# Cross-attention scores as 32-bit matmuls in four row tiles, keys and queries unsplit on chip

## Chip, core and metric

One core of one Trainium2 chip runs the whole program in one launch. The metric is the device time of that launch in microseconds (us), the median of the runs shown. TensorE is called PE (its weight loads PEld), VectorE DVE, ScalarE ACT, GpSimd POOL and SyncE SP.

## What is computed

A small Perceiver block on two batches of 512 tokens of 512 numbers, three layers with a residual each. The first, cross-attention to 8192 context rows of 384 numbers with 16 heads of 32 dimensions, fills three quarters of the time and is the one that is changed:

```python
def _L0_xattn_ref(x, context, context_mask, Wq, Wk, Wv, Wo):
    scale = hd ** (-0.5)                                   # hd = 32
    q = (x @ Wq).reshape(B, N, HEADS, hd).transpose(0, 2, 1, 3)
    k = (context @ Wk).reshape(B, M, HEADS, hd).transpose(0, 2, 1, 3)
    v = (context @ Wv).reshape(B, M, HEADS, hd).transpose(0, 2, 1, 3)
    scores = jnp.einsum('bhid,bhjd->bhij', q, k) * scale
    scores = jnp.where(context_mask[:, None, None, :], scores, max_neg)
    attn = jax.nn.softmax(scores, axis=-1)
    out = jnp.einsum('bhij,bhjd->bhid', attn, v)
    return out.transpose(0, 2, 1, 3).reshape(B, N, DIM) @ Wo

x = x + _L0_xattn_ref(_layernorm(x), ctx_768, mask, Wq, Wk, Wv, Wo)
x = x + _L0_attn_ref(_layernorm(x), ...)    # causal self-attention with amplitudes and phases
x = x + _L0_ffn_ref(_layernorm(x), ...)     # 16 experts, the best two of each token
```

## The kernel before

The program is written by hand, engine by engine; each engine runs its instructions in the order written, and semaphores (`e.wait_ge`, `then_inc`) join them. After a prologue (layer norm, queries of both batches, keys and values of the first context block, a bound on the scores) comes one loop of 512 steps (`STEPS`). Step i belongs to batch i // 256, context block kb = i // 16 (512 rows of context), head group g = i // 4 % 4 (four heads of 32) and chunk ch = i % 4 (128 context rows).

A step on PE (L1451 to L1485) is:
- Scores, L1464: four heads, each 128 context rows by 512 tokens. Keys and queries are held as two 16-bit halves, high and low; `kst` and `qst` stack the halves of a head's 32 dimensions on 128 partitions, so that one contraction over 128 partitions sums all products of the halves. The 128 context rows go in four column tiles of 32, so a step has 16 matmuls of 128 x 32. They write banks 0 to 3 of `ps` in two halves of two heads; `sc` counts the halves.
- A third of a unit behind each of three halves of every two steps, L1116 and L1113: a unit is a quarter of the keys (u < 4) or of the values (u > 3) of the next context block, nine products of 16-bit halves in four column tiles, 36 matmuls. Units alternate between banks 6 and 7 (`bank`).
- Behind each odd step the values of the two steps before, L1217: four heads as four column tiles, 32-bit, summed over the four chunks in bank 4 or 5.

ACT takes the exponential of each score half into `pt`, a ring of six halves (L1733), copies each finished unit out (L1549 for keys, L1553 for values, after odd steps) and makes the high halves of the context (L1741). DVE adds the probabilities into `dacc` for the denominators (L1881, `adds`), drains a group's values into `oacc` (L1892, `drain`), and makes the low halves of keys (L1824, `k_low`) and context (L2203). SP stores each key unit to memory and loads it back twice to stack the halves (`k_move`, L918 to L925); the queries go the same way (`q_store`, `q_load`).

At the end of a batch (`SIDE`) PE sums `dacc` over its partitions (`finish`, L1192), DVE divides, and PE projects four tiles (`project`, L1201), in steps 246 to 278 for batch 0. In the last 16 steps, which have no units, half of the denominators are summed on PE (`ON_PE`, L1222). After the loop come the self-attention (its scores, L1346, are 32-bit matmuls in two row tiles of 64; its values, L1361 and L1365, are in column tiles of 32) and the experts.

In the prologue PE makes a bound from one score chunk of each head group (L1177), with the queries of batch 1 between (L1153); DVE reduces it (L1855) and splits these queries (L1832, L1834).

Of the kernel before, what the change touches and what calls it, by code (L numbers as in the profile page):

```python
# [16 lines left out]
WS = 64.0  # L17
CS = 16.0
# [17 lines left out]
KEYS_DONE = 16 * 32  # L36
PROJECTED = ("kw0", "kw1", "kw2", "kw3", "qw0", "qw1", "qw2", "qw3")
PROJECTED_FROM = (16 * 32,) * 4 + (32,) * 4
# [327 lines left out]
def bank_users():  # L366


    number, empties = {}, []

    def user(what, name, value):
        number[what] = len(empties)
        empties.append((name, value))

    def unit(kb, u):
        place = FIRST_KEYS.index(u) if kb == 0 and u < 4 else u
        user((kb, u), *(("klo", 4 * kb + place + 1) if u < 4 else ("vev", 4 * kb + u - 3)))

    for u in (0, 1, 4, 5, 6, 7):
        unit(0, u)  # L380
    for i in range(STEPS):
        if i % 2 == 0 and i // 16 < 31:
            unit(i // 16 + 1, i % 16 // 2)
        if i in SIDE and SIDE[i][1]:
            user(SIDE[i], "okr", 4 + SIDE[i][2] + 1)
    user(("finish", 1, 3), "okr", 8)
    user("flag", "flag", 1)
    for t in range(4):
        user(("project", 1, t), "x2", 5 + t)
    return number, empties  # L390


SIDE = {246 + 4 * g: ("finish", 0, g) for g in range(4)}
SIDE |= {266 + 4 * t: ("project", 0, t) for t in range(4)}
SIDE |= {502 + 4 * g: ("finish", 1, g) for g in range(3)}
BANK_OF, EMPTIED = bank_users()
BESIDE = {what: i // 4 for i, what in SIDE.items() if what[1] == 0}


def beside_bank(what):  # L400

    return 4 + (BESIDE[what] + 1) % 2
MOMENTS = (298, 330, 362, 394)
ROOTED = 426
ON_PE = [i for i in range(STEPS - 16, STEPS) if i % 4 > 1]


def unit_bank(kb, u):

    return 4 + u % 2 if kb == 0 and u in (2, 3) else 6 + BANK_OF[kb, u] % 2  # L410
# [285 lines left out]
def before_in(bank, j):  # L696
# [7 lines left out]
 pool dve act hi0 chi lo0 wsplit split var root norm n1 xt xTc qry qlo unit khi klo vev maxs max1 bias esl  # L704
# [7 lines left out]
def build(nc, A, out):  # L712
    ctx = ExitStack()
    with ctx:
# [8 lines left out]
        kscr = nc.dram_tensor("kscr", [2, 4, 128, 2, 512], F16).ap()  # L723
        qscr = nc.dram_tensor("qscr", [8, 128, 2, 512], F16).ap()
# [35 lines left out]
        qst = sb("qst", [128, 16, 512], F16, s1)  # L760
        kst = sb("kst", [128, 2, 16, 512], F16, s1)
# [6 lines left out]
        khl = wf_[:, 9216:10240].bitcast(F16).rearrange("p (a b c) -> p a b c", a=2, b=2)  # L768
# [9 lines left out]
        kx = sb("kx", [128, 2, 2, 512], F16, s0)  # L778
        qhl = wo.rearrange("p a b -> p (a b)").bitcast(F16).rearrange("p (a b c) -> p a b c", a=4, b=2)
# [4 lines left out]
        pt = sb("pt", [128, 6, 2, 512], F32, s1)  # L784
# [45 lines left out]

        def halves(kb, u):
            return kx[:, u - 2] if kb == 0 and u > 1 else khl[:, u % 2]
# [48 lines left out]
        def sp(e):  # L881
# [7 lines left out]
            def q_load(b, g):  # L889
                e.wait_ge(S[f"qw{g}"], 16 * (b + 1))  # L890
                if b:
                    e.wait_ge(S["sc"], 2 * (16 * 15 + 4 * g + 3) + 2)
                for j2 in range(2):
                    for t in range(2):
                        e.dma_start(qst[64 * j2 + t:64 * j2 + 64:2, 4 * g:4 * g + 4, :],
                                    qscr[4 * b + g, :, j2, :].rearrange("(h r) k -> r h k", h=4)
                                    ).then_inc(S[f"qx{g}"], 16)

            def q_store(b, g):
                e.wait_ge(S["qlo"], 4 * b + g + 1)  # L900
                e.dma_start(qscr[4 * b + g], qhl[:, g]).then_inc(S[f"qw{g}"], 16)

            def k_store(g):
                e.wait_ge(S["klo"], FIRST_KEYS.index(g) + 1)
                e.dma_start(kscr[0, g], halves(0, g)).then_inc(S[f"kw{g}"], 16)

            def k_load(g):
                e.wait_ge(S[f"kw{g}"], 16)
                for half, name in ((0, "kr"), (64, "ku")):
                    e.dma_start(kst[half:half + 64, 0, 4 * g:4 * g + 4, :],  # L910
                                kscr[0, g].rearrange("(h r) t k -> (r t) h k", h=4)).then_inc(S[f"{name}{g}"], 16)

            def k_move(kb, g):
                j = kb % 2
                e.wait_ge(S["klo"], 4 * kb + g + 1)
                if kb > 1:
                    e.wait_ge(S[f"kr{g}"], 16 * (kb - 1))
                e.dma_start(kscr[j, g], khl[:, g % 2]).then_inc(S[f"kw{g}"], 16)  # L918
                e.wait_ge(S[f"kw{g}"], 16 * (kb + 1))
                if kb > 1:  # L920
                    e.wait_ge(S["sc"], 2 * (16 * (kb - 2) + 4 * g + 3) + 2)
                e.dma_start(kst[0:64, j, 4 * g:4 * g + 4, :],
                            kscr[j, g].rearrange("(h r) t k -> (r t) h k", h=4)).then_inc(S[f"kr{g}"], 16)
                e.wait_ge(S[f"kr{g}"], 16 * (kb + 1))
                e.dma_start(kst[64:128, j, 4 * g:4 * g + 4, :],  # L925
                            kst[0:64, j, 4 * g:4 * g + 4, :]).then_inc(S[f"ku{g}"], 16)

# [8 lines left out]
            for g in FIRST_KEYS:  # L936
                k_store(g)
            for g in FIRST_KEYS:
                k_load(g)
            q_store(0, 0)  # L940
            q_store(0, 1)
            q_load(0, 0)
            q_store(0, 2)
            q_load(0, 1)
            q_store(0, 3)
            q_load(0, 2)
            q_load(0, 3)
            for g in range(4):
                q_store(1, g)
            e.dma_start(esl[:], A["sls"].partition_broadcast(128)).then_inc(S["late"], 16)  # L950
            e.dma_start(wr[:], A["router"].rearrange("(k p) n -> p k n", p=128)).then_inc(S["late"], 16)
            for g in range(4):
                e.wait_ge(S[f"qw{g}"], 32)
            e.dma_start(wo, A["wo"].rearrange("(k p) n -> p k n", p=128)).then_inc(S["late"], 16)
            e.wait_ge(S["bias"], 2)
            for i in range(STEPS):
                kb, g, ch = i // 16, i // 4 % 4, i % 4
# [5 lines left out]
                if i == 496:  # L963
                    e.wait_ge(S["unit"], 256)
                    e.wait_ge(S["split"], 31)
                    for x in range(4):
                        e.wait_ge(S[f"kw{x}"], 16 * 32)
                    for w, n in enumerate(("wqa", "wka", "wqp", "wkp", "wv2")):
                        e.dma_start(wsm[:, w], A[n].rearrange("(k p) n -> p k n", p=128)).then_inc(S["ws"], 16)
                if ch == 3 and kb == 15:  # L970
                    q_load(1, g)
                u = i % 16 // 2
                if i % 2 and u < 4 and kb < 31:
                    k_move(kb + 1, u)
# [118 lines left out]
        def pe(e):  # L1093
            def bank(what):
                k = BANK_OF[what]
                if k > 1:
                    e.wait_ge(S[EMPTIED[k - 2][0]], EMPTIED[k - 2][1])
                return 6 + k % 2

            def beside(what):  # L1100
                e.wait_ge(S["oac"], BESIDE[what])
                return beside_bank(what)
# [1193 lines left out]
```

## Time and profile before

| what | value |
|---|---|
| median of 3 runs | 1919.81 us (1919.7 to 1920.45) |
| span of the profiled execution | 1915.6 us |
| loop of 512 steps, first to last score | 64.4 to 1485.9 us |
| PE, DVE, ACT busy, share of the span | 96%, 89%, 76% |

The profile is one execution. A group of rows names a line, an engine, an operation, out and in tiles and the shape; a shape such as 128*32 says how many rows and columns of the PE array an instruction uses. A 32-bit matmul of the program leaves two records on PE. Ends of matmuls are modelled, so the distance from start to start tells more than a duration. In a timeline, equal neighbours are merged: the start is that of the first, the duration reaches to the modelled end of the last.

### The profile page before, as it was taken

The page shows a single profiled execution, that of the slowest core. Times are in us where ns is not written, and L with a number is a line of the kernel's source. Part 1 is how long each engine was busy: PE and PEld are TensorE (multiplying, and loading weights), DVE is VectorE, ACT ScalarE, POOL GpSimd, SP SyncE. Part 2 cuts the span into 40 slices and gives each one's busy share as a digit, 9 for nine tenths or more (in the row PEclk, how much of TensorE's full clock was granted, in tenths as well). Part 3 has the DMA queues.
Part 4 walks back from the last instruction along what each step waited for, and adds up shares of the span by engine and source line. Part 5 has one row for each costly group of instructions (what it writes and reads, how often), then busy time and mean ns, then how long its engine had stood idle before and what let it go on. Part 6 is the DMA issues. An engine that isn't in the chain of part 4 may idle for free.

```text
span 1915.6 us, 56880 instructions
## 1 busy us (share of the span) xinstructions
PE 1841.6 (96%) x24652; PEld 812.1 (42%) x24652; DVE 1706.8 (89%) x1530; ACT 1457.6 (76%) x1660; POOL 45.9 (2%) x57
## 2 busy tenths in 40 slices
PE   8999999999999998999999999999998989998895
PEld 4444444444444443334444444444442445556431
DVE  6899999999999999979999999999998588788655
ACT  2699999999988987869998888989987465555121
POOL 2000000000000000000000000000000000001103
PEclk9999999999999999999999999999999999999998
DMA  8333333333333333322333333333333000005795
GB/s 262 119 95 100 105 98 101 106 106 106 101 95 98 99 84 101 111 68 78 90 101 84 84 90 90 96 90 96 89 79 122 24 1 1 2 1 207 245 307 165
DMA packets 113773, 196.21 MB, mean 102 GB/s; under 512 B 10352, under 2 KB 64624, under 8 KB 113520
## 3 DMA queue, kind: packets, MB, share of 16 engines
q1 hardware_dynamic: 110528, 183.33, 32.6%
q0 software_dynamic: 2560, 8.39, 1.3%
q8 instruction: 199, 3.26, 0.7%
q10 hardware_dynamic: 432, 0.79, 0.1%
q14 instruction: 54, 0.44, 0.1%
HBM read 109.63 MB, written 50.33 MB: 84 GB/s over the span
## 4 chain that ended last, share of the span: by engine, by line
PE 40%; DVE 40%; issue 15%; ACT 3%; DMA 1%; POOL 1%; DVEq 0%; POOLq 0%; SPq 0%; ACTq 0%
DVE dacc L1881 31%; PE ps L1217 8%; PE ps L1464 7%; PE ps L1116 4%; PE ps L1113 4%; PE ps L1306 3%; PE ps L1244 2%; DVE wsm L1824 2%; DVE wsm L2203 2%; PE ps L1346 2%; PE ps L1201 2%; PE ps L1269 2%; PE ps L1153 1%; PE ps L1301 1%; PE ps L1315 1%
## 5 line engine op out<-in xcount | busy, mean ns | idle before, releaser
L1733 ACT ACTIVATE pt<-ps,bias 128x1024 f32<-128x1024 f32 x1024 | 1096.9, 1114 | 182.0 <-PE ps L1464 99.2
L1881 DVE TENSOR_TENSOR dacc<-dacc,pt 128x2048 f32<-128x2048 f32 x496 | 1135.0, 2288 | 42.9 <-ACT pt L1733 16.2
L1464 PE MATMUL ps<-qst,kst 128*32 128x512 f16 x8192 | 620.7, 380 | 12.1 <-ACT pt L1733 10.1
L1217 PE MATMUL ps<-pt,vt 128*32 128x512 f32 x4096 | 485.1, 592 | 0.0
L1464 PEld LDWEIGHTS ps<-qst,kst 128*32 128x32 f16 x8192 | 211.6, 97 | 367.1 <-issue 153.4
L1116 PE MATMUL ps<-wsm 128*32 128x512 f16 x4608 | 314.9, 380 | 0.0
L1113 PE MATMUL ps<-wsm 128*32 128x512 f16 x4464 | 305.7, 379 | 0.0
L1217 PEld LDWEIGHTS ps<-pt,vt 128*32 128x32 f32 x4096 | 123.9, 110 | 211.0 <-issue 145.7
L1116 PEld LDWEIGHTS ps<-wsm 128*32 128x32 f16 x4608 | 125.4, 97 | 125.7 <-issue 3.2
L1113 PEld LDWEIGHTS ps<-wsm 128*32 128x32 f16 x4464 | 120.8, 97 | 121.0 <-issue 2.0
L1824 DVE SCALAR_TENSOR_TENSOR wsm<-ps,wsm 128x512 f16<-128x512 f32 x126 | 86.0, 683 | 8.1 <-ACT wsm L1549 8.0
L1892 DVE TENSOR_TENSOR oacc<-ps,oacc 128x512 f32<-128x512 f32 x120 | 82.1, 684 | 1.8 <-PE ps L1222 1.4
L1553 ACT ACTIVATE vt<-ps 128x512 f32<-128x512 f32 x128 | 77.0, 602 | 3.9 <-PE ps L1116 3.9
L1549 ACT ACTIVATE wsm<-ps 128x512 f16<-128x512 f32 x126 | 75.1, 597 | 0.0
L2203 DVE SCALAR_TENSOR_TENSOR wsm<-wsm 128x512 f16<-128x512 f32 x90 | 61.5, 683 | 0.0
L1741 ACT ACTIVATE wsm<-wsm 128x512 f16<-128x512 f32 x90 | 56.0, 622 | 0.0
L1062 POOL DMA_INDIRECT xbuf<-xn,diu x13 | 13.1, 1006 | 1731.8 <-DVE diu L2152 1728.4
L1692 ACT ACTIVATE pT<-ps 128x768 f32<-128x768 f32 (+1 forms) x32 | 28.9, 917 | 30.4 <-PE ps L1346 30.3
L1306 PE MATMUL ps<-wsm,xT 128*128 128x512 f16 x216 | 50.7, 380 | 1.1 <-DVE negs L2086 0.8
L1346 PE MATMUL ps<-QT,KT 64*128 64x128 f32 x640 | 47.8, 286 | 3.6 <-ACT pT L1692 3.6
L1346 PEld LDWEIGHTS ps<-QT,KT 64*128 64x128 f32 x640 | 39.4, 187 | 20.4 <-issue 20.4
L2249 DVE COPY hT<-ps 128x256 f32<-128x256 f32 x16 | 6.8, 425 | 42.2 <-PE ps L1255 41.9
(229 smaller groups left out, 1231.2 us busy)
## 6 DMA issues: line engine op xcount, KB each, us to landing
kst<-kscr SPq DMA_DIRECT2D x132, 256.0 KB, 3.5
kscr<-wsm SPq DMA_DIRECT2D x126, 256.0 KB, 3.5
kst<-kst SPq DMA_DIRECT2D x124, 256.0 KB, 3.4
wsm<-in_ctx SPq DMA_DIRECT2D x31, 768.0 KB, 5.3
wx<-in_gate SPq DMA_DIRECT2D x10, 512.0 KB, 8.2
wx<-in_fc SPq DMA_DIRECT2D x10, 512.0 KB, 9.5
wx<-in_proj SPq DMA_DIRECT2D x10, 512.0 KB, 9.2
qst<-qscr SPq DMA_DIRECT2D x32, 128.0 KB, 3.2
```

What stands on the lines that cost most here:

```text
L1113: p = e.matmul(ps[r:r + 32, at, :], wk[:, wi, c, f:f + 32], chl[:, j, ci_, c, :], start=n == 0, stop=n == 8)
L1116: p = e.matmul(ps[r:r + 32, at, :], chl[:, j, ci_, c, f:f + 32], wv[:, wi, c, :], start=n == 0, stop=n == 8)
L1217: p = e.matmul(ps[32 * h:32 * h + 32, 4 + n % 2, :], vt[:, kb % 2, ch, c:c + 32], pt[:, (2 * i + h // 2) % 6, h % 2, :], start=ch == 0, st ...
L1306: p = e.matmul(ps[:, b0 + n, :], xhl[:, t % 2, xi, c * 128:c * 128 + 128], whl[w0 + n][:, wi, c, :], start=m == 0, stop=m == 11)
L1346: m = e.matmul(ps[:, bk + h, o:o + 128], KT[64 * h:64 * h + 64, hp + j, c:c + 128], QT[64 * h:64 * h + 64, t % 3, hp + j, :], start=True, ...
L1464: p = e.matmul(ps[r:r + 32, 2 * half + h2, :], kst[:, kb % 2, h, ch * 128 + r:ch * 128 + r + 32], qst[:, h, :], start=True, stop=True)
L1553: e.activation(vt[:, j, u - 4, :], ps[:, at, :], ACT.Copy, scale=1.0 / (WS * CS)).then_inc(S["vev"], 1)
L1733: e.activation(pt[:, (2 * i + half) % 6], ps[:, 2 * half:2 * half + 2, :], ACT.Exp, bias=bias[:, 4 * kb + ch:4 * kb + ch + 1], scale=SCORE ...
L1824: e.scalar_tensor_tensor(out=hl[:, 1], in0=ps[:, at, :], scalar=KS / (WS * CS), in1=hl[:, 0], op0=ALU.mult, op1=ALU.subtract).then_inc(S[" ...
L1881: e.tensor_tensor(own_heads, own_heads, probs, ALU.add).then_inc(S["add"], 1)
L1892: e.tensor_tensor(oacc[:, g, :], ps[:, 4 + n % 2, :], oacc[:, g, :], ALU.add).then_inc(S["oac"], 1)
L2203: low = e.scalar_tensor_tensor(out=chl[:, j, 1, c], in0=craw[:, j, c], scalar=CS, in1=chl[:, j, 0, c], op0=ALU.mult, op1=ALU.subtract)
```

## The change

Keys and queries are kept as 32-bit numbers on chip: `kst` is [128, 2, 4, 512] and `qst` [128, 2, 4, 512] in 32 bits, written by the copy out of the unit's bank (ACT) and by one scaling of the queries (DVE). The low halves of keys and queries (`k_low`, the second operation of `queries`) and all stores and loads of keys and queries on SP are gone. A head's 32 dimensions lie on 32 partitions, so the four heads of a group are four row tiles of 32 x 128, one matmul each. Scores use six banks in turn, three pairs (`score_at`, `pair_of`); values have bank 6 alone, units bank 7 alone. The ring `pt` has ten halves. PE's order for steps 2k and 2k + 1 is scores, values of the two steps before, scores, one whole unit. The denominators and projections of batch 0 move to steps 254 to 283, each in place of that turn's values, which follow a turn later. The bound of the prologue uses the same row tiles.

```diff
-        qst = sb("qst", [128, 16, 512], F16, s1)
-        kst = sb("kst", [128, 2, 16, 512], F16, s1)
+        qst = sb("qst", [128, 2, 4, 512], F32, s1)
+        kst = sb("kst", [128, 2, 4, 512], F32, s1)
...
-        pt = sb("pt", [128, 6, 2, 512], F32, s1)
+        pt = sb("pt", [128, RING, 2, 512], F32, s1)
...
+def pair_of(e):
+    return (e + 2) % 3
+def score_at(i, h):
+    return 2 * pair_of(2 * i + h // 2) + h % 2
+def unit_bank(kb, u):
+    return 7 if kb else (6, 7, 4, 5, 6, 7, 6, 7)[u]
...
+SIDE = {127 + 2 * g: ("finish", 0, g) for g in range(4)}
+SIDE |= {135 + 2 * t: ("project", 0, t) for t in range(4)}
...
             def values(i):
-                if ch == 0 and n > 1:
-                    e.wait_ge(S["oac"], n - 1)
...
+                elif ch == 0:
+                    e.wait_ge(S["oac"], n)
...
-                    p = e.matmul(ps[32 * h:32 * h + 32, 4 + n % 2, :], vt[:, kb % 2, ch, c:c + 32],
+                    p = e.matmul(ps[32 * h:32 * h + 32, 6, :], vt[:, kb % 2, ch, c:c + 32],
...
+            def scores(i):
+                b, kb, g, ch = i // 256, i // 16, i // 4 % 4, i % 4
+                if ch == 0:
+                    e.wait_ge(S["klo"], max(key_place(kb, x) for x in range(g + 1)))
+                if i:
+                    e.wait_ge(S["ex"], 2 * i - 1)
+                for r in range(4):
+                    p = e.matmul(ps[:, score_at(i, r), :], kst[32 * r:32 * r + 32, kb % 2, g, ch * 128:ch * 128 + 128],
+                                 qst[32 * r:32 * r + 32, b, g, :], start=True, stop=True)
+                    if r % 2:
+                        p.then_inc(S["sc"], 1)
...
-            for i in range(STEPS):
...
-                for half in range(2):
-                    if i:
-                        e.wait_ge(S["ex"], 2 * i - 1 + half)
-                    for h2 in range(2):
-                        h = 4 * g + 2 * half + h2
-                        for r in range(0, 128, 32):
-                            p = e.matmul(ps[r:r + 32, 2 * half + h2, :],
-                                         kst[:, kb % 2, h, ch * 128 + r:ch * 128 + r + 32], qst[:, h, :], start=True,
-                                         stop=True)
-                    p.then_inc(S["sc"], 1)
...
+            for k in range(STEPS // 2):
+                scores(2 * k)
+                what, b, x = SIDE.get(k, ("", 0, 0))
+                if what:
+                    e.wait_ge(S["oac"], (k - 1) // 2)
+                if what == "finish":
+                    finish(b, x)
+                elif what == "project":
+                    project(b, x, 6)
+                for i in VALUES[k]:
+                    values(i)
+                scores(2 * k + 1)
+                if 0 < k < 248:
+                    whole(k // 8 + 1, k % 8)
...
-                    e.activation(halves(kb, u)[:, 0], ps[:, at, :], ACT.Copy, scale=KS / (WS * CS)).then_inc(S["khi"], 1)
+                    e.activation(kst[:, j, u], ps[:, at, :], ACT.Copy, scale=KS / (WS * CS)).then_inc(S["klo"], 1)
...
-                    if i > 2:
-                        e.wait_ge(S["av"], i - 2)
-                        e.wait_ge(S["add"], added(i - 3))
+                    if i > 4:
+                        e.wait_ge(S["av"], i - 4)
+                        e.wait_ge(S["add"], added(i - 5))
...
-                e.tensor_scalar(qhl[:, g, 0], ps[:, 4 + i % 2, :], KS, None, ALU.mult).then_inc(S["dve"], 1)
-                e.wait_ge(S["dve"], own.up())
-                e.scalar_tensor_tensor(out=qhl[:, g, 1], in0=ps[:, 4 + i % 2, :], scalar=KS, in1=qhl[:, g, 0],
-                                       op0=ALU.mult, op1=ALU.subtract).then_inc(S["qlo"], 1)
+                e.tensor_scalar(qst[:, b, g], ps[:, 4 + i % 2, :], KS, None, ALU.mult).then_inc(S["qlo"], 1)
...
-                if i % 2 and i % 16 < 8 and kb < 31:
-                    k_low(kb + 1, i % 16 // 2)
```

## Rows read from the trace of the kernel before

**Rows 1.** The page: busy time by engine, and one costly group.

```profile
PE 1841.6 (96%) x24652; PEld 812.1 (42%) x24652; DVE 1706.8 (89%) x1530; ACT 1457.6 (76%) x1660; POOL 45.9 (2%) x57
...
L2203 DVE SCALAR_TENSOR_TENSOR wsm<-wsm 128x512 f16<-128x512 f32 x90 | 61.5, 683 | 0.0
```

**Rows 2.** Windows, score line alone: stretch, PE busy (count), PEld busy (count), clock, DMA, GB/s.

```profile
100.00:700.00 600.00, 268.27 (x3544) 92.23 (x3544) 1.00 0.36 100
...
740.00:880.00 140.00, 50.75 (x656) 17.10 (x656) 0.99 0.31 87
880.00:1430.00 550.00, 245.10 (x3228) 84.11 (x3232) 1.00 0.33 90
```

**Rows 3.** Timeline of PE in the loop: start, duration, engine, line, operation, tiles, count.

```profile
700.78 1.89 PE L1217 MATMUL ps<-pt,vt 128*32 128x512 f32 x16
...
702.50 0.60 PE L1464 MATMUL ps<-qst,kst 128*32 128x512 f16 x8
...
702.93 0.82 PE L1116 MATMUL ps<-wsm 128*32 128x512 f16 x12
...
703.58 0.60 PE L1464 MATMUL ps<-qst,kst 128*32 128x512 f16 x8
```

**Rows 4.** Groups by form, 100 to 700 us: busy us, mean ns, idle before.

```profile
L1881 DVE TENSOR_TENSOR dacc<-dacc,pt 128x2048 f32<-128x2048 f32 x220 | 503.5, 2289 | 13.4 <-ACT pt L1733 0.6
L1733 ACT ACTIVATE pt<-ps,bias 128x1024 f32<-128x1024 f32 x443 | 475.3, 1114 | 54.1 <-DVE dacc L1881 32.1 <-PE ps L1464 20.9
...
L1824 DVE SCALAR_TENSOR_TENSOR wsm<-ps,wsm 128x512 f16<-128x512 f32 x56 | 38.2, 683 | 0.1
L1892 DVE TENSOR_TENSOR oacc<-ps,oacc 128x512 f32<-128x512 f32 x53 | 36.3, 684 | 0.0
L1549 ACT ACTIVATE wsm<-ps 128x512 f16<-128x512 f32 x56 | 33.3, 595 | 0.0
```

**Rows 5.** Windows, all lines: PE, PEld, DVE, ACT, POOL busy (count), clock, DMA.

```profile
100.00:700.00 600.00, 599.39 (x9308) 252.30 (x9304) 586.10 (x371) 545.86 (x596) 0.00 (x0) 1.00 0.36 100
```

**Rows 6.** Waits, 100 to 700 us: total us, times, longest.

```profile
ACT pt L1733 <- DVE dacc L1881: 32.1, 74, 0.8
```

**Rows 7.** Timeline of PE in the self-attention, where tile shapes follow each other.

```profile
1588.61 1.46 PE L1306 MATMUL ps<-wsp,xT 128*128 128x512 f16 x6
1590.00 1.16 PE L1346 MATMUL ps<-QT,KT 64*128 64x128 f32 x16
1591.09 0.66 PE L1315 MATMUL ps<-ident,qc 128*128 128x128 f32 x4
...
1599.60 0.64 PE L1361 MATMUL ps<-pT,sv 128*32 128x128 f32 x16
1600.06 0.40 PE L1365 MATMUL ps<-pr,ones 128*32 128x128 f32 x8
1600.39 0.94 PE L1346 MATMUL ps<-QT,KT 64*128 64x128 f32 x12
1601.26 1.06 PE L1431 MATMUL ps<-wr,aR 128*128 128x16 f32 x8
```

**Rows 8.** Timeline of weight loads there, two narrow windows: one load, then two.

```profile
1617.37 0.18 PEld L1346 LDWEIGHTS ps<-QT,KT 64*128 64x128 f32 x1 [0.23 <-issue]
...
1617.37 0.22 PEld L1346 LDWEIGHTS ps<-QT,KT 64*128 64x128 f32 x2 [0.23 <-issue]
```

**Rows 9.** Groups by form on PE, 740 to 880 us, the hand-over of batches.

```profile
L1201 PE MATMUL ps<-xn 128*128 128x512 f32 x32 | 18.0, 645 | 0.4 <-DVE oacc L1889 0.4
L1192 PE MATMUL ps<-dacc,ones 128*32 128x512 f32 x24 | 3.5, 658 | 4.3 <-DVE oacc L1892 4.3
```

**Rows 10.** Timeline of the prologue's end.

```profile
56.44 1.03 PE L1177 MATMUL ps<-qst,kst 128*128 128x512 f16 x4
...
57.30 3.60 PE L1153 MATMUL ps<-xT,wq 128*128 128x512 f32 x8
...
61.66 0.69 DVE L1834 SCALAR_TENSOR_TENSOR xn<-ps,xn 128x512 f16<-128x512 f32 x1
```

More of the change, by code:

```diff
@@ L393, with key_place @@
[L393 to L402, printed above, removed]
+def key_place(kb, u):
+    return 4 * kb + (FIRST_KEYS.index(u) if kb == 0 else u) + 1
+def pair_of(e):
+    return (e + 2) % 3
+def score_at(i, h):
+    return 2 * pair_of(2 * i + h // 2) + h % 2
@@ new lines, in unit_bank, with emptied_before, value_turns @@
+def unit_bank(kb, u):
+    return 7 if kb else (6, 7, 4, 5, 6, 7, 6, 7)[u]
+def emptied_before(kb, u):
+    if (kb, u) == (1, 0):
+        return "vev", 4
+    return ("klo", 4 * kb + u) if 0 < u < 5 else ("vev", 4 * kb + u - 4)
+SIDE = {127 + 2 * g: ("finish", 0, g) for g in range(4)}
+SIDE |= {135 + 2 * t: ("project", 0, t) for t in range(4)}
+CLOSING = {250 + 2 * g: g for g in range(3)}
+LAST_BANKS = (7, 6, 7, 6)
+LAST_EMPTIED = (("okr", 8), ("flag", 1), ("x2", 5), ("x2", 6))
+def value_turns():
+    turns, waiting = [], []
+    for k in range(STEPS // 2):
+        waiting += [2 * k - 2, 2 * k - 1] if k else []
+        turns.append([] if k in SIDE else waiting)
+        waiting = waiting if k in SIDE else []
+    return turns
@@ L1119, in unit, with free_unit, whole @@
                     p.then_inc(S["unit"], 1)
-            def whole(u):
-                unit(0, u, 0, 9, bank((0, u)))
+            def free_unit(kb, u):
+                if kb == 0:
+                    e.wait_ge(S["klo" if u < 6 else "vev"], (3, 4, 1, 2)[u - 4])
+                else:
+                    name, value = emptied_before(kb, u)
+                    e.wait_ge(S[name], value)
+            def whole(kb, u):
+                free_unit(kb, u)
+                unit(kb, u, 0, 9, unit_bank(kb, u))
             def first_keys():
@@ L1166, in pe @@
             for u in range(4, 8):
-                whole(u)
+                whole(0, u)
             turned(range(4, 8))
@@ L1170, in pe @@
             for g in range(4):
-                e.wait_ge(S[f"kr{g}"], 16)
-                e.wait_ge(S[f"ku{g}"], 16)
-                e.wait_ge(S[f"qx{g}"], 64)
+                e.wait_ge(S["klo"], 4)
+                e.wait_ge(S["qlo"], g + 1)
                 if g:
                     e.wait_ge(S["maxs"], g)
-                for h in range(4):
-                    p = e.matmul(ps[:, h, :], kst[:, 0, 4 * g + h, 0:128], qst[:, 4 * g + h, :], start=True, stop=True)
+                for r in range(4):
+                    p = e.matmul(ps[:, r, :], kst[32 * r:32 * r + 32, 0, g, 0:128], qst[32 * r:32 * r + 32, 0, g, :],
+                                 start=True, stop=True)
                 p.then_inc(S["max1"], 1)
                 queries(1, g)
-            at = bank((1, 0))
-            unit(1, 0, 0, 6, at)
+            free_unit(1, 0)
+            unit(1, 0, 0, 6, 7)
             e.wait_ge(S["maxs"], 5)
@@ L1485, in pe @@
-            values(STEPS - 3)
+            for k in range(STEPS // 2):
+                scores(2 * k)
+                what, b, x = SIDE.get(k, ("", 0, 0))
+                if what:
+                    e.wait_ge(S["oac"], (k - 1) // 2)
[8 more added lines that the diff above has]
+                    whole(k // 8 + 1, k % 8)
+                if k in CLOSING:
+                    finish(1, CLOSING[k])
@@ L1493, in pe @@
                 self_piece(ev)
-            at = bank("flag")
             e.wait_ge(S["flagm"], 1)
-            e.matmul(ps[0:1, at, 0:128], flg[:, 0:1], ident[:], start=True, stop=True).then_inc(S["flagm"], 1)
+            e.matmul(ps[0:1, 6, 0:128], flg[:, 0:1], ident[:], start=True, stop=True).then_inc(S["flagm"], 1)
             for ev in first["p23"][1:]:
@@ L2208, in dve @@
                     adds(i)
-                if i and i % 4 == 0:
-                    drain(i // 4 - 1)
-            drain(127)
+                if i % 4 == 3:
+                    drain(i // 4)
             sums(1, 3)
```

215 lines of the change are left out of this document (46 added, 169 removed).

## The prediction

> **What bounds the kernel now.** I read the page first: PE is busy 96% of the span, DVE 89%, ACT 76% [rows 1]. Such shares mix stages, so next I cut the 512-step loop out of the span. The windows of one score line count its matmuls, 16 a step: 3544 of them in 100 to 700 us are 221.5 steps, 2.709 us each; 3228 in 880 to 1430 us are 201.75 steps, 2.726 us each; together 2.717 us. Between them, 740 to 880 us, 41 steps take 140 us: at 2.717 us they would take 111.4, so the hand-over from batch 0 to batch 1 costs 28.6 us on top [rows 2].
>
> Then I ask which engine fills 2.717 us. A busy PE says little, so I count layers: four 32-column tiles run side by side, and a layer's price is the distance between starts. Eight 16-bit matmuls (two layers) go from 702.50 to 702.93, 0.43 us; twelve from 702.93 to 703.58, 0.65 us; sixteen 32-bit records (four layers; each 32-bit matmul leaves two records) from 700.78 to 702.50, 1.72 us [rows 3]. So a 16-bit layer is 0.216 us and a 32-bit layer 0.43 us. Two steps are 8 score layers (1.73 us), 9 layers of one context unit (1.94) and 4 value layers (1.72): 5.39 us, **2.695 us a step**. The reader is to see that this is 99% of the 2.717 us: between the three kinds of group nothing is lost, each starts where the last one's layers end. DVE is as close: 2.289 us for the add, a quarter each of a drain (0.684) and a key low half (0.683), 3/16 of a context low half (0.683, [rows 1]) are 2.76 us by durations; they overlap by about 0.08 us at each small one, as the stage's DVE busy time, 586.1 of 600 us, shows, which is 2.65 us a step. ACT has 545.9 of 600 us, 2.46 us a step [rows 4, 5]. PE and DVE bound the loop together, PE first. An edit that only frees DVE or the DMA queues can gain at most what separates 2.717 from 2.695: 494 x 0.022 = 11 us, and part of the hand-over.
>
> **The change, part by part.** The profiled execution's span is 1915.6 us; the median of the runs shown is 4.2 us above it. I sum against the span and add 4.2 at the end.
>
> **Score matmuls.** Sixteen 16-bit matmuls in 32-column tiles become four 32-bit ones in four tiles of 32 rows and 128 columns. If the four run side by side, that is 2 layers of 0.43 us, 0.86 us a step, what 4 layers of 0.216 us cost now: no gain and no loss. No row shows four row tiles. The nearest is the later self-attention, 32-bit in two tiles of 64 rows: 16 records take 1.09 us (1590.00 to 1591.09) and 12 take 0.87 (1600.39 to 1601.26); the 4 more are two layers more, 0.11 us a layer of 128 columns, the pace of a single tile for two matmuls [rows 7]. Two row tiles do run at once; I take four as well, and keep two at a time (0.86 us more a step) as a rival. The Trainium skill, "TensorE: Matmul & The Clock Gate", table in Part 3, gives 3.07 times for four row tiles of 512 columns instead of 4; by it the four would take 4 x 0.86 / 3.07 = 1.12 us, an estimate, 0.26 us more a step.
>
> **Changing the tile shape.** This is the term that decides. Now everything in the loop is 128 rows x 32 columns; after the change each step goes in and out of 32 x 128. Per two steps the order on PE is scores, two values, scores, one whole unit: two entries into row tiles, two ways out. The same self-attention rows change shape all the time, and start-to-start times show the price. Three groups [rows 7]: six 16-bit matmuls ahead of a change, 1588.61 to 1590.00, 1.39 us for 6 x 0.216 = 1.30: 0.10 over. 16 + 8 32-bit records in 32-column tiles ahead of a change, 1599.60 to 1600.39, 0.79 us for 6 layers of 0.11: 0.13 over. The 64-row groups, 0.87 for 6 layers and 1.09 for 8: 0.21 over, both times. Inside one shape nothing is over [rows 3]. The cause stands in the loads: within a shape a group's weights are loaded under the matmuls before it, after a change the first load waits for them and is itself waited for, 0.18 us for 128 columns of 32 bits [rows 8]. The Trainium skill, "TensorEngine Tiling (Array Packing)", Key Properties, says the same against this change: a change of tiling mode, not of the tile alone, drains the engine. The trace agrees at 0.10 to 0.21 us a change; leaving the change out gives rival (b).
>
> Four row tiles need four first loads. In the 64-row group the second load starts about 0.04 us after the first (one load alone ends after 0.18, two after 0.22) [rows 8]. So a row group here is 0.21 + 2 x 0.035 = 0.28 over. Lower bound 0.21, if more row tiles cost nothing (a gain is excluded: no group starts before the layers ahead of it end); upper bound 0.32, if each further load takes half of a 0.11 us layer, the steady pace of the two-tile loads. Two steps: 2 x 0.28 + 0.13 + 0.10 = 0.79 us (0.65 to 0.87), a step 0.395 us (0.325 to 0.435). I take the middle value, the row nearest in operation and type. PE per step becomes 2.695 + 0.395 = **3.09 us** (3.02 to 3.13).
>
> **What is removed.** DVE loses the key low half (0.683 us every fourth step) and the second operation of each query; SP loses all stores and loads of keys and queries; six score banks let scores(i) start once the first exponential of step i-1 is done, and the ring of ten lets ACT run two steps further ahead. ACT's waits for adds fall away, 32.1 us in 600 [rows 6]. None of it is late next: DVE at 2.50 (2.65 less a quarter of 0.6) and ACT at 2.46 us stay under 3.09. Gain on the path: nothing beyond what the period already says.
>
> **New waits.** Scores now wait as a whole for one exponential, with PE's values and units queued behind; a unit (1.94 us) or two values (1.72 us) lie between, longer than the exponential of 1.1 us it waits for, so the wait is covered; without that cover it would be about 0.5 us a step. One value bank instead of two: values(4n) wait for drain(n-1). Between the end of one group's values and the next group's lie scores, a unit and scores, some 4.2 us, against an add (2.29) and a drain (0.68): covered. One unit bank: the copy out (0.6 us) has the same 4 us. ACT's copy waits for a unit that ends about when its two exponentials do; PE doesn't wait for it.
>
> **Loop.** Steps 2 to 495, 494 of them: 494 x (0.395 - 0.022) = +184 us (150 to 204), the 0.022 being what a step has now beyond PE's own work.
>
> **Hand-over.** The four denominators (two 32-bit layers each) and four projections (8 records of 0.43 us each, not tiled) are 4 x 0.86 + 4 x 3.44 = 17.2 us of PE work that stays [rows 9]; of the 28.6 us, 11 are waits, 4.3 of them in one row [rows 9], and should shrink as DVE has slack; four more shape changes come in. I take -8 us (-11 to +3).
>
> **Prologue.** The four score maxima take 0.86 us each now (56.44 to 57.30) and 0.86 + 0.38 after, with a change on both sides: +1.5. The last query's second DVE operation, 0.69 us ahead of the bias, goes [rows 10]: -0.7. The DMA round trip was not waited for there. Together +1 us (-1 to +3). Tail of the last 16 steps and all later stages: 0; without units the scores there run from exponential to exponential, before and after.
>
> Sum: 184 - 8 + 1 = +177: span 2092.6, time **2097 us**, 9% slower. With the ends: 150 - 11 - 1 = +138 (2058) and 204 + 3 + 3 = +210 (2130).
>
> **Rivals.** (a) *The first loads are longer.* If each of the four row tiles' first load waits for the one before, a row group is 0.21 + 2 x 0.18 = 0.57 over, 0.29 us more a step: 512 x 0.29 = 148 more, 2245 us. Against it: two loads of two tiles do overlap [rows 8].
> (b) *The other side: the shape change costs nothing here.* Place: entry to and exit from the scores. If the row tiles' loads run ahead under the values and the units, as loads do within a shape, PE is 2.695 us a step: 494 x 0.022 = -11, the hand-over -8, prologue +1: -18, 1902 us. It decides once the four changes of two steps cost under 0.07 us together (0.022 x 2, and 7 us / 494 x 2). For it: nothing in the scores' operands is late. Against it: every change in the trace that I looked at is over by 0.10 or more [rows 7].
> (c) *The four tiles don't run four at once.* Two at a time: 512 x 0.86 = 440 more, 2537 us. Against it: the 64-row pair and the 32-column quads run at the full pace [rows 3, 7]. By the 3.07 of the Trainium skill ("TensorE: Matmul & The Clock Gate", Part 3) the time would lie between the forecast and this, 512 x 0.26 = 133 above the forecast, an estimate.
>
> **How the numbers follow.** Chances: forecast 0.82, (a) 0.06, (b) 0.06, (c) 0.06. The predicted time is the forecast's, 2097. Its bounds are 2058 to 2130; for the steady price of a fourth tile, seen nowhere, I widen to 2035 to 2165, which leaves out (b), (c) and the far end of (a). About 0.2% (4 us) can be told from no change. Faster 0.06 is (b); within 0.2% needs (b) with a few hundredths of a microsecond left, 0.01; slower 0.93.
>
> **What would show it.** In the profile after: steps at 3.09 us by the score line's count; start to start, a row-tiled score group of 8 records about 1.14 us (0.86 + 0.28), two values about 1.85, a unit about 2.04; score loads that begin only after the matmuls before have streamed; DVE busy near 82% in the loop and ACT waiting for scores. Wrong would be: score groups of 0.86 us (b), of 1.4 us (a), of 2 us (c), or steps longer than the PE groups' sum, which would put the loss on a wait that I called covered.

## Result, and the profile after

The changed kernel takes **2062.19 us** (median of 4 runs, 2060.25 to 2065.52) against 1919.76 us (4 runs, 1919.69 to 1920.45) of the kernel before: a ratio of 1.0745, 95% interval 1.0729 to 1.076. That is 142 us more; the forecast was 177 more (2097 us), the range 2035 to 2165.

The page of the changed kernel: busy time by engine, the chain that ended last by engine, and the groups that answer to those of before.

```profile
PE 1994.2 (97%) x20572; PEld 718.4 (35%) x20572; DVE 1638.3 (80%) x1394; ACT 1471.4 (71%) x1660; POOL 45.2 (2%) x57
...
PE 91%; DVE 4%; ACT 2%; DMA 1%; issue 1%; POOL 0%; POOLq 0%; SPq 0%; DVEq 0%; ACTq 0%
...
L1659 ACT ACTIVATE pt<-ps,bias 128x1024 f32<-128x1024 f32 x1024 | 1085.9, 1112 | 313.3 <-PE ps L1169 313.2
L1793 DVE TENSOR_TENSOR dacc<-dacc,pt 128x2048 f32<-128x2048 f32 x496 | 1135.0, 2288 | 169.7 <-ACT pt L1659 168.1
L1169 PE MATMUL ps<-qst,kst 32*128 32x512 f32 x4096 | 583.9, 640 | 9.1 <-ACT pt L1659 9.0
...
L1042 PE MATMUL ps<-wsm 128*32 128x512 f16 x4608 | 271.6, 380 | 0.0
L1039 PE MATMUL ps<-wsm 128*32 128x512 f16 x4464 | 263.8, 380 | 0.0
```

DVE has lost 68.5 us of work against [rows 1] and waits 168 us for ACT; ACT waits 313 us for PE's scores; PE is busy for nearly the whole span although it has 4080 records fewer. The two unit lines wait for nothing at all (0.0). So the rows point at PE, and at time that is neither a wait for another engine nor a matmul.

The windows of the same kernel: first all lines (PE, PEld, DVE, ACT, POOL busy with their counts, clock), then the score line alone, 8 records a step.

```profile
100.00:700.00 600.00, 600.00 (x6748) 189.76 (x6740) 503.52 (x287) 493.81 (x533) 0.00 (x0) 1.00 0.09 26
```

```profile
100.00:700.00 600.00, 226.24 (x1588) 62.16 (x1592) 1.00 0.09 26
800.00:960.00 160.00, 52.92 (x376) 14.37 (x368) 1.00 0.05 16
960.00:1530.00 570.00, 215.32 (x1512) 59.03 (x1512) 1.00 0.05 15
```

1588 / 8 = 198.5 steps in 600 us are 3.02 us a step, 1512 / 8 = 189 in 570 us the same; and starts of the score line far apart in the trace give 3.026 throughout (the period of the timeline below, 6.06 us for two steps, agrees), where [rows 2] gave 2.717. In 800 to 960 us, 47 steps take 160 us: 160 - 47 x 3.026 = 17.8 us for the hand-over, where it was 28.6 before; both come from counts of whole steps and are good to about 3 us. The granted clock is 1.00, its upper level of 2.4 GHz, in all stretches, as in [rows 5].

One period of PE in the timeline of the changed kernel:

```profile
699.56 1.14 PE L1169 MATMUL ps<-qst,kst 32*128 32x512 f32 x8
700.63 1.92 PE L1151 MATMUL ps<-pt,vt 128*32 128x512 f32 x16
702.49 1.14 PE L1169 MATMUL ps<-qst,kst 32*128 32x512 f32 x8
703.56 2.13 PE L1039 MATMUL ps<-wsm 128*32 128x512 f16 x36
705.62 1.14 PE L1169 MATMUL ps<-qst,kst 32*128 32x512 f32 x8
```

Start to start: scores 1.07 us (twice), values 1.86, a unit 2.06. The work in them is 0.86, 1.72 and 1.94 us [rows 3], so 0.21, 0.14, 0.21 and 0.12 us are over: 0.68 us in two steps. Here is where they lie, in the timeline of the weight loads of the same period, the last line from a window that ends just behind the first four loads:

```profile
700.63 0.16 PEld L1151 LDWEIGHTS ps<-pt,vt 128*32 128x32 f32 x8 [0.76 <-issue]
...
702.49 0.31 PEld L1169 LDWEIGHTS ps<-qst,kst 32*128 32x128 f32 x8 [0.84 <-ACT pt L1659]
703.56 1.63 PEld L1039 LDWEIGHTS ps<-wsm 128*32 128x32 f16 x36 [0.76 <-issue]
```

```profile
702.49 0.20 PEld L1169 LDWEIGHTS ps<-qst,kst 32*128 32x128 f32 x4 [0.84 <-ACT pt L1659]
```

At each change of shape the weight loads have been idle for 0.42 us (behind a unit) to 0.84 us and begin only with their own group; inside a group they run under the matmuls. The `ACT pt` named as what the score loads waited for is not what held them: the exponential that this group needs had ended by 701.86 us, 0.6 us earlier. The four first loads of a score group all end within 0.20 us; one alone takes 0.18 [rows 8].

### The profile page after: what moved, and what is told of

It is laid out like the page before. It is cut to its first block, busy times and chain, and to the rows that moved or that the text cites. A ratio compares the mean times of both kernels' runs of the same rounds, so it can differ in the third digit from the quotient of the medians.

```text
span 2058.5 us, 47771 instructions
## 1 busy us (share of the span) xinstructions
PE 1994.2 (97%) x20572; PEld 718.4 (35%) x20572; DVE 1638.3 (80%) x1394; ACT 1471.4 (71%) x1660; POOL 45.2 (2%) x57
## 4 chain that ended last, share of the span: by engine, by line
PE 91%; DVE 4%; ACT 2%; DMA 1%; issue 1%; POOL 0%; POOLq 0%; SPq 0%; DVEq 0%; ACTq 0%
PE ps L1169 27%; PE ps L1151 23%; PE ps L1042 13%; PE ps L1039 12%; PE ps L1254 3%; PE ps L1192 2%; PE ps L1295 1%; PE ps L1087 1%; PE ps L1134 1%; PE ps L1217 1%; PE ps L1249 1%; ACT pt L1659 1%; PE ps L1263 1%; PE ps L1310 1%; PE ps L1325 1%
## 5 line engine op out<-in xcount | busy, mean ns | idle before, releaser
L1659 ACT ACTIVATE pt<-ps,bias 128x1024 f32<-128x1024 f32 x1024 | 1085.9, 1112 | 313.3 <-PE ps L1169 313.2
L1169 PE MATMUL ps<-qst,kst 32*128 32x512 f32 x4096 | 583.9, 640 | 9.1 <-ACT pt L1659 9.0
L1151 PE MATMUL ps<-pt,vt 128*32 128x512 f32 x4096 | 491.6, 598 | 0.9 <-ACT pt L1659 0.9
L1169 PEld LDWEIGHTS ps<-qst,kst 32*128 32x128 f32 x4096 | 160.0, 182 | 335.8 <-ACT pt L1659 216.8
L1042 PE MATMUL ps<-wsm 128*32 128x512 f16 x4608 | 271.6, 380 | 0.0
L1039 PE MATMUL ps<-wsm 128*32 128x512 f16 x4464 | 263.8, 380 | 0.0
L1151 PEld LDWEIGHTS ps<-pt,vt 128*32 128x32 f32 x4096 | 107.6, 109 | 346.8 <-issue 340.9
L1042 PEld LDWEIGHTS ps<-wsm 128*32 128x32 f16 x4608 | 111.9, 96 | 192.7 <-issue 94.8
L1039 PEld LDWEIGHTS ps<-wsm 128*32 128x32 f16 x4464 | 108.0, 96 | 188.1 <-issue 94.1
L1474 ACT ACTIVATE kst<-ps 128x512 f32<-128x512 f32 x128 | 76.2, 598 | 0.0
L1192 PE MATMUL ps<-wx,xeT 128*64 128x512 f32 x160 | 43.3, 593 | 0.7 <-ACT xeT L1512 0.7
L1519 ACT ACTIVATE sg<-ps 128x256 f32<-128x256 f32 x16 | 6.1, 384 | 47.2 <-PE ps L1192 47.2
```

Source lines behind the costliest of these rows:

```text
L1039: p = e.matmul(ps[r:r + 32, at, :], wk[:, wi, c, f:f + 32], chl[:, j, ci_, c, :], start=n == 0, stop=n == 8)
L1042: p = e.matmul(ps[r:r + 32, at, :], chl[:, j, ci_, c, f:f + 32], wv[:, wi, c, :], start=n == 0, stop=n == 8)
L1151: p = e.matmul(ps[32 * h:32 * h + 32, 6, :], vt[:, kb % 2, ch, c:c + 32], pt[:, (2 * i + h // 2) % RING, h % 2, :], start=ch == 0, stop=ch ...
L1169: p = e.matmul(ps[:, score_at(i, r), :], kst[32 * r:32 * r + 32, kb % 2, g, ch * 128:ch * 128 + 128], qst[32 * r:32 * r + 32, b, g, :], st ...
L1192: p = e.matmul(ps[64 * c:64 * c + 64, 6 + s, :].rearrange("p (w n) -> p w n", w=2), xeT[:, s, k * 128 + 64 * c:k * 128 + 64 * c + 64], wei ...
L1474: e.activation(kst[:, j, u], ps[:, at, :], ACT.Copy, scale=KS / (WS * CS)).then_inc(S["klo"], 1)
```

## Experiments

The theory is that PE's time at each change of tile shape is the whole loss. The rivals are the new order with its single banks, and a row group that is slow throughout.

**The change of shape alone.** The kernel before, with a tiny matmul in a row tile ahead of each step's scores; then the same matmul in the shape of its neighbours. One run each, beside a median of 1919.29 us before. The two differ in the width of the load as well, 128 columns against 32; the run with sixteen narrow tiles, further down, pays the same for an entry with loads of 32 columns.

```diff
                 for half in range(2):
+                    if half == 0:
+                        e.matmul(ps[:, 0, 0:16], ones[0:32, 0:128], ones[0:32, 0:16], start=True, stop=True)
```

> The kernel before, with one tiny 32-bit matmul of 32 rows x 128 columns (16 columns of data, result overwritten by the scores) ahead of each step's scores: two changes of tile shape a step, nothing else. If a change of shape is what costs: 0.10 out of the 16-bit columns, 0.21 around the row group, 0.03 to 0.05 for the matmul itself, less the 0.02 of slack, about 0.33 us a step, 512 x 0.33 = +169: 2089 us (2070 to 2105). If the loss of the change came from its waits, its banks or its 32-bit scores instead: as the control with the same matmul in the old shape, under 1945 us.

```diff
+                        e.matmul(ps[0:32, 0, 0:16], ones[:, 0:32], ones[:, 0:16], start=True, stop=True)
```

> Control to the run above: the same tiny 32-bit matmul as 128 rows x 32 columns, the shape of all its neighbours. Expected by the theory of shape changes: the matmul alone, 0.02 to 0.05 us a step, 1925 to 1945 us. If any extra matmul or its 32-bit type costs a drain: near 2089 us as the run above.

Measured: 2116.21 us with the change of shape, 27 us above the expected 2089 and outside its range, and 1930.07 us without it, as expected. So 11 us are the price of the additional matmul, and 186 us that of its shape, 512 entries and exits. PE in the first of the two:

```profile
699.32 0.82 PE L1116 MATMUL ps<-wsm 128*32 128x512 f16 x12
700.07 0.39 PE L1462 MATMUL ps<-ones 32*128 32x16 f32 x2
700.39 0.62 PE L1466 MATMUL ps<-qst,kst 128*32 128x512 f16 x8
```

```profile
700.07 0.29 PEld L1462 LDWEIGHTS ps<-ones 32*128 32x128 f32 x2 [0.42 <-ACT pt L1735]
```

The unit's twelve take 0.75 us instead of 0.65 [rows 3], and the tiny group holds the engine for 0.32 us with 16 columns a pass: 0.42 us for one entry and one way out. 512 x (0.42 - 0.02), the 0.02 being slack of the step before, are 205 us; 197 were measured. Less the 0.02 us (11 us / 512) that the matmul costs in the neighbours' shape, the pair is 0.05 to 0.07 us dearer than the changed kernel's own pair (0.21 + 0.14 or 0.12). What differs in the rows is the second 32-bit record: in the tiny group it has no long pass of matmuls that hides its 128-column load (the two loads of the group take 0.29 us, where one takes 0.18); in the changed kernel the second four loads lie under 0.43 us of matmuls. That this is the whole difference was not tried apart.

**Two more changes in the changed kernel.** The same tiny matmul in the middle of each unit.

```diff
+                    if again is not None and n == 5 and r == 0:
+                        e.wait_ge(S["ex"], 2 * again - 2)
+                        e.matmul(ps[:, score_at(again, 0), 0:16], ones[0:32, 0:128], ones[0:32, 0:16], start=True,
+                                 stop=True)
```

> The changed kernel with the tiny row-tiled matmul in the middle of each unit (into a score bank whose wait is already over): six changes of shape in two steps instead of four. Theory: 0.33 us in two steps, 494 x 0.165 = +81 on 2062: 2143 us (2130 to 2155), linear in the number of changes. If PE's time in the changed kernel is hidden by other waits: 2062 to 2075 us.

Measured: 2166.86 us, 104.7 over the changed kernel, 0.42 us for each of 247 units and above the expected range. PE around one unit:

```profile
703.75 1.26 PE L1043 MATMUL ps<-wsm 128*32 128x512 f16 x20
704.94 0.39 PE L1038 MATMUL ps<-ones 32*128 32x16 f32 x2
705.26 1.05 PE L1043 MATMUL ps<-wsm 128*32 128x512 f16 x16
```

The first twenty take 1.19 us from start to start, 0.11 over their 1.08, and the tiny group again 0.32. PE is where every added change shows in full, and the price of a pair is that of the tiny matmul before, not the 0.33 expected.

**What an entry consists of.** The score matmuls in sixteen tiles of 32 x 32, whose loads are 32 columns wide.

```diff
-                    p = e.matmul(ps[:, score_at(i, r), :], kst[32 * r:32 * r + 32, kb % 2, g, ch * 128:ch * 128 + 128],
-                                 qst[32 * r:32 * r + 32, b, g, :], start=True, stop=True)
+                    for c in range(0, 128, 32):
+                        p = e.matmul(ps[c:c + 32, score_at(i, r), :],
+                                     kst[32 * r:32 * r + 32, kb % 2, g, ch * 128 + c:ch * 128 + c + 32],
+                                     qst[32 * r:32 * r + 32, b, g, :], start=True, stop=True)
```

> The changed kernel with each score matmul cut into four of 32 columns: sixteen tiles of 32 rows and 32 columns, the same results, the same row tiles at entry, but each load is 32 columns wide instead of 128. The question is what the 0.21 us that a group of row-tiled scores is over its matmuls' own 0.86 consists of. Load theory: most of it is the first 128-column load of 32 bits, which ends 0.18 us after its start where a 32-column load of 16 bits takes about 0.06; the entry falls by some 0.1 us, a group of scores from 1.07 us start to start to about 0.97, a step from 3.026 to about 2.93: some 2010 us (1990 to 2040). Drain theory: the entry is the emptying of the array and nothing of it is the load: within 0.5% of 2062. Issue theory: 32 records instead of 8 in a group take longer to issue than their 0.86 us last; then a step is longer, 2100 or more.

Measured: 2069.11 us (2068.44 to 2069.78), 1.0783 times the kernel before (1.0761 to 1.0804), 0.3% above the changed kernel. By the time alone the drain theory has it, and the other two missed. The trace tells more. A group of the page, the timeline of PE, and windows of the score line from 701.66 us on (behind the busy time of PE and of PEld the records that were running in the window; no matmul had ended yet):

```profile
L1170 PEld LDWEIGHTS ps<-qst,kst 32*32 32x32 f32 x16384 | 119.6, 103 | 336.3 <-ACT pt L1661 216.2
```

```profile
701.66 1.14 PE L1170 MATMUL ps<-qst,kst 32*32 32x512 f32 x32
702.73 2.13 PE L1039 MATMUL ps<-wsm 128*32 128x512 f16 x36
```

```profile
701.66:701.70 0.04, 0.04 (x7) 0.04 (x10) 1.00 0.00 0
701.70:701.74 0.04, 0.04 (x13) 0.04 (x22) 1.00 0.00 0
701.74:701.78 0.04, 0.04 (x16) 0.04 (x31) 1.00 0.00 0
```

And the moment at which the second records of the 32-bit matmuls begin to run, first in the changed kernel (first records from 702.49), then here (first records from 701.66):

```profile
702.49:703.02 0.53, 0.53 (x4) 0.31 (x8) 1.00 0.00 0
703.02:703.03 0.01, 0.01 (x6) 0.00 (x0) 1.00 0.00 0
```

```profile
702.10:702.11 0.01, 0.01 (x16) 0.00 (x0) 1.00 0.00 0
702.11:702.12 0.01, 0.01 (x18) 0.00 (x0) 1.00 0.00 0
```

A load takes 0.10 us instead of 0.18, and the second records follow the first after 0.45 us instead of 0.53: the 0.08 us of a shorter load are gained there in full, as the load theory had it. (Its 0.06 us for a 16-bit load of 32 columns was too short: the units' loads take 0.096 us on this run's page.) But sixteen tiles start one after another, 7 by 701.70, 13 by 701.74, 16 by 701.78, about 0.007 us apart, and the last starts some 0.10 us behind the first. 0.10 + 0.10 is what 0.18 + 3 x 0.007 is: the group takes 1.07 us again. So the 0.21 us of an entry are accounted for by one load in the open and the tiles' starts; both theories missed that a narrower load needs more tiles. That the emptying of the array has no part in it is not shown: no run enters row tiles with a load under 0.10 us, and this one changed load and starts together.

**Is it paid per entry or per round?** Each step's four score matmuls twice in a row.

```diff
-                for r in range(4):
+                for r in (0, 1, 2, 3, 4, 5, 6, 7):
+                    r, again = r % 4, r < 4
...
-                    if r % 2:
+                    if r % 2 and not again:
```

> The changed kernel with each step's four score matmuls issued twice in a row (the second writes the same values over the first). Theory: the four row tiles run four at a time and what is over is paid once an entry, so that a step grows by the matmuls' own time alone, 2 layers of 0.43 us = 0.86 us: 510 x 0.86 = +439, about 2500 us, and a group of scores takes 1.07 + 0.86 = 1.93 us from its start to the next group's. Rival: the 0.21 us lie on every round of four row tiles (each round's loads wait for the round before); a step then grows by 1.07 us, +546, about 2608 us, and a group takes 2.14 us.

Measured: 2501.34 us (one run), 439.2 more than the changed kernel, 0.858 us a step. PE in the timeline:

```profile
701.41 2.00 PE L1170 MATMUL ps<-qst,kst 32*128 32x512 f32 x16
703.35 1.92 PE L1151 MATMUL ps<-pt,vt 128*32 128x512 f32 x16
```

1.94 us instead of 1.07. Eight 32-bit records of 512 columns in four row tiles take 0.86 us, a quarter of what they would take one after another (8 x 0.43). So the tiles reach 4.0 times once they are entered, and what is over is paid once an entry; a single group with its entry reaches 3.44 / 1.07 = 3.2 times. The table in Part 3 of the Trainium skill's "TensorE: Matmul & The Clock Gate" gives 3.07 times for four row tiles of 512 columns. This run differs from it with the 4.0 times of a group that is already entered, and the measurement decides.

**The order and the banks alone.** The new order, six score banks, one bank each for values and units, with the 16-bit scores in 32-column tiles and the split keys of before.

```diff
             def scores(i):
...
+                    for r in range(0, 128, 32):
+                        p = e.matmul(ps[r:r + 32, score_at(i, h), :],
+                                     kst[:, kb % 2, 4 * g + h, ch * 128 + r:ch * 128 + r + 32], qst[:, 4 * g + h, :],
+                                     start=True, stop=True)
```

> The organisation of the change without its row tiles: PE's order (scores, two values, scores, a whole unit), six score banks, one bank for values and one for units, but 16-bit scores in 32-column tiles from keys and queries that are split and sent through memory as before; ring of six, hand-over in the units' bank. If the organisation is free and only the shape costs: PE's 2.695 us a step, at or just under the kernel before, 1900 to 1920 us. If the single banks, the whole units or the joint wait of both score halves cost: above 1950 us, up to 2062 if they are all of the loss.

Measured: 1955.35 us (1953.94 to 1956.84), ratio 1.0192 (1.0175 to 1.0209): 36 us slower, without one change of shape in the loop, so the organisation is not free by itself. The unit lines on the page of this run:

```profile
L1114 PE MATMUL ps<-wsm 128*32 128x512 f16 x4608 | 270.7, 379 | 18.9 <-DVE wsm L1830 17.2
...
L1111 PE MATMUL ps<-wsm 128*32 128x512 f16 x4464 | 263.0, 379 | 17.8 <-DVE wsm L1830 17.5
```

PE waits 36.7 us on these lines, 34.7 of them for the single unit bank, which DVE's key low half gives back late, behind an add and a drain. The changed kernel has no low half there, and its unit lines wait 0.0. So the same loss without that low half, in both kernels:

```diff
-                e.scalar_tensor_tensor(out=hl[:, 1], in0=ps[:, at, :], scalar=KS / (WS * CS),
-                                       in1=hl[:, 0], op0=ALU.mult, op1=ALU.subtract).then_inc(S["klo"], 1)
+                w = slice(0, 16) if kb else slice(0, 512)
+                e.scalar_tensor_tensor(out=hl[:, 1, w], in0=ps[:, at, w], scalar=KS / (WS * CS),
+                                       in1=hl[:, 0, w], op0=ALU.mult, op1=ALU.subtract).then_inc(S["klo"], 1)
```

> The organisation of the changed kernel (order of scores, values, scores and a whole unit; six score banks; one bank each for values and units) with the 16-bit scores in 32-column tiles, as in the run of the order alone that gave 1955 us, and with DVE's low half of the keys cut to 16 columns from the second key block on; it leaves the low halves of the keys out. Theory: the 36 us that the order alone lost are PE's waits for that low half, which frees the single unit bank late; with it gone the order costs nothing, PE works at its own 2.695 us a step, and the time is 1895 to 1915 us, the same as the kernel before without the low half, within 0.5%. Rival: the loss lies in the order itself or in the single banks; the time stays within 0.5% of 1955.

> The kernel before with DVE's low half of the keys cut from 512 columns to 16 from the second key block on; it leaves the low halves of the keys out, and all its PE work stays. DVE loses about 0.6 us of every fourth step's work, 0.15 us a step of 2.65. Theory that PE bounds the loop at 2.695 of 2.717 us a step: the gain is at most 494 x 0.022 = 11 us and a part of the hand-over's 11 us of waits: 1898 to 1918 us. Rival, that DVE bounds the loop with PE: 494 x 0.15 = 74 us less, down to about 1846.

Measured: 1916.61 us in the new order (1914.97 to 1918.45; ratio 0.9992, 0.9983 to 1.0002) and 1900.8 us in the old one (1900.58 to 1903.03; ratio 0.9909, 0.9892 to 0.9926). The first takes back 38.7 us, so the late low half was most of what the order lost. Not all: 1916.61 lies above its range (1895 to 1915) and 16 us above the run in the old order, where the theory had them within 0.5%. Like for like, the order costs 36 us with the low half and 16 without most of it. From the starts of the score lines, a step of the loop takes 2.721 us in the new order and 2.693 in the old one, 0.028 x 494 = 14 us. The waits, 100 to 700 us, show at least one reason: even the thin low half stands in DVE's queue behind the drain, and the units' weight loads wait 15 us for it, while PE's 221 steps there are 6 us longer in all.

```profile
PEld ps L1114 <- DVE wsm L1831: 7.5, 14, 0.5
PEld ps L1111 <- DVE wsm L1831: 7.5, 14, 0.5
```

The hand-over is longer as well: in 740 to 880 us the score lines count 632 / 16 = 39.5 steps in the new order and 677 / 16 = 42.3 in the old one, 7.6 us at 2.7 us a step. Its cause was not tried apart; in this run the hand-over also uses the units' bank. In the changed kernel the unit lines wait 0.0.

The old order without the low half runs at PE's own pace, in the windows of its score line:

```profile
100.00:700.00 600.00, 269.65 (x3564) 96.20 (x3568) 1.00 0.36 101
```

3564 / 16 = 222.75 steps in 600 us are 2.694 us, the 2.695 of the prediction. This relief of DVE thus gives the kernel before 17 us, 0.9%, and with PE at its own pace a greater one could only shorten the hand-over.

**A version for those 0.9%.** Nothing left out: ACT copies the key units out in 32 bits, and the idle POOL makes both halves from the copy, in 27 of the 31 blocks.

```diff
+            for kb in filter(by_pool, range(32)):
+                for u in range(4):
+                    e.wait_ge(S["khi"], 4 * kb + u + 1)
+                    e.tensor_copy(halves(kb, u)[:, 0], att[:, 2 + u % 2]).then_inc(S["pool"], 1)
+                    e.wait_ge(S["pool"], d.up())
+                    e.tensor_tensor(halves(kb, u)[:, 1], att[:, 2 + u % 2], halves(kb, u)[:, 0],
+                                    ALU.subtract).then_inc(S["klo"], 1)
```

> The kernel before with the split of the keys taken off DVE and nothing left out: in 27 of the 31 key blocks of the loop (all but the four around the hand-over) ACT copies the unit out in 32 bits, and POOL, idle until now, writes the high and the low halves from that copy. Theory: DVE loses 0.683 us of every fourth step in these blocks, PE's own 2.695 us a step become the period, and the time is that of the run with the thin low half, about 1901 us (1898 to 1907), 0.9% under the kernel before and the fastest of all. Rival: POOL's work on the same memory slows DVE's adds or ACT's copies while it runs (the add longer than 2.288 us in the trace); what DVE is rid of comes back as longer adds, and the time stays at 1915 or above.

Measured: 1958.61 us (1957.22 to 1959.87), ratio 1.0213 (1.0193 to 1.0233): slower by 40 us, the rival's side. The groups by form, 100 to 600 us:

```profile
L1896 DVE TENSOR_TENSOR dacc<-dacc,pt 128x2048 f32<-128x2048 f32 x176 | 442.2, 2512 | 13.5 <-ACT pt L1748 0.6 <-DVE dacc L1896 0.5
...
L1067 POOL TENSOR_TENSOR wsm<-xn,wsm 128x512 f16<-128x512 f32 x44 | 139.7, 3174 | 3.5
...
L1065 POOL CAST wsm<-xn 128x512 f16<-128x512 f32 x44 | 106.0, 2408 | 247.3 <-ACT xn L1563 247.2
L1907 DVE TENSOR_TENSOR oacc<-ps,oacc 128x512 f32<-128x512 f32 x43 | 29.2, 680 | 0.0
```

The add takes 2.51 us instead of 2.29 [rows 4], which costs DVE 0.22 us a step where the low half had cost 0.17; the drain, which reads one operand from `ps`, stays at 0.68. In the whole run the 259 adds with no POOL operation beside them take 2.29 us, the 173 wholly beside POOL's operations 2.66. The other DVE operation with two operands in SBUF, the context low half, hardly meets POOL (89 of 90 run apart from it), so its 0.68 us tell nothing. The Trainium skill, "SBUF — State Buffer", section "SBUF: two separate sides", says that a DVE operation with two inputs in SBUF and a GpSimd operation that reads SBUF take turns at one pair of ports, each for its whole instruction. The trace agrees in that the add is slowed and the drain is not; it differs in how much, as an add grows by 0.4 us on average and by 1.0 at most, while POOL's operations last 2.4 to 3.2.

The longer adds are not shown to be the whole 40 us. In this version a unit's bank still counts as free only when POOL's second operation has ended, though that no longer reads the bank, and PE waits for it on both unit lines, 11 of the 500 us:

```profile
PE ps L1126 <- POOL wsm L1067: 5.9, 19, 0.4
PE ps L1123 <- POOL wsm L1067: 5.4, 17, 0.4
```

A version without that wait was not run.

## Why the prediction was right, and where it was off

**Bound.** PE first, at 2.695 us a step: shown by the run without the key low half (2.694), and DVE's relief is worth 17 us, which fits 11 and a part of the hand-over.

**Four row tiles at once** (0.86 us a step, no gain and no loss): shown by the doubled scores, 0.858. Rival (c) is out.

**The change of shape is the loss:** shown by the pair of tiny matmuls, 186 us for 512 pairs against 11 without the shape, and by the rows. Rival (b), a free change, is out, and so is (a), loads one after the other: the four first loads end within 0.20 us, not 0.72.

**Its size was over, and this is the step that failed:** "2 x 0.035" for the first loads of the third and fourth tile. I had taken the 0.04 us between the two loads of the 64-row group as the price of each further tile. In the changed kernel four loads take 0.20 us together, about 0.007 each behind the first, so that a row group is 0.21 over, the lower bound, not 0.28. Why the two loads of the 64-row group lie further apart was not followed. The ways out were 0.14 and 0.12 where I had 0.13 and 0.10. In two steps 0.68 us instead of 0.79, a step 3.026 instead of 3.09: 494 x 0.064 = 32 of the 35 us by which the time was forecast too long.

**Hand-over:** forecast 8 us less, measured 28.6 - 17.8 = 11 less, the lower end, by the count of steps. From the start of step 2 to that of step 496 the loop takes 1513.4 us instead of 1374.1, 139.3 more, of which 494 x (3.026 - 2.717) = 153 are the period; so the hand-over is nearer 13 less, just beyond the range. **Prologue:** forecast +1; the first score comes at 65.38 us instead of 64.44, +0.9. **The last 16 steps**, put at 0, take 3.3 us more (45.2 instead of 41.9 from the first to the last start of their scores); why was not followed. The spans differ by 2058.5 - 1915.6 = 142.9 us. That the period, the hand-over by count and the prologue alone already make 153 - 11 + 1 = 143 is luck: the hand-over's error and the last steps cancel.

**Covered waits:** none of the three came up; the unit lines wait 0.0, the score line 9.1 us in the whole span and 0.0 from 100 to 700 us. But the sentence that one unit bank is free because the copy out has 4 us of time holds only together with the unsplit keys: with the low half still there, PE waits 34.7 us for the same bank.

## What to carry to other kernels

Row tiles cost this loop nothing in matmul time; they cost at the border. Count the entries and ways out in the loop, 0.33 to 0.35 us a pair here and 0.40 for a tiny group, and set them against what the change takes off the engine that bounds. The price is paid once an entry, so work of one shape belongs together: two entries and two ways out added 0.68 us, 13%, to the 5.39 us of PE's work in two steps. The relief of DVE and of the DMA queues (196 MB to 89 MB) could give back little, since PE was the bound. Single banks are only as good as the last reader's place in its engine's queue.

## What was not expected of the hardware

First loads into different row tiles nearly coincide (0.20 us for four, 0.18 for one), and so a group of four row tiles costs no more to enter than one of two; and with sixteen tiles of 32 columns in place of four of 128 the price of entering was the same, since they save 0.08 us of load and lose 0.08 us in their starts. POOL's element-wise work on 128 x 512 takes 2.4 to 3.2 us and slows an add of two SBUF operands beside it, by 0.22 us on average from 100 to 600 us and by 0.37 for the adds wholly beside it.
